# Four PSUM banks for the maxima ahead of the first step, and three new order tables

### Which function is being tuned?

```python
# block 0
q, k, v = (xn @ w + b for each), xn = layer_norm(x, norm_w, norm_b)
att = softmax(q k^T + (1 - mask) * -1e6 over keys)            # per head, 512 x 512
y = att @ v
h = layer_norm(y, ...) * (1 + scale) + shift
x = x + silu(h) @ out_w + out_b
# block 1
xn = layer_norm(x, ...)
q = softmax(xn @ Wq + bq over the 16 features of a head)
k = softmax(masked(xn @ Wk + bk) over tokens)
attn = k^T v;  y = q attn                                     # per head, 16 x 16
h = layer_norm(y, ...) * (1 + scale) + shift
x = x + silu(h) @ out_w + out_b
```

### What does the change do?

The maxima ahead of the first step take four banks in turn (the two of `m_ps` and the two of `s_ps`); the first score products wait for the last reduction of their bank. SyncE waits for the rows of group 0 (`c_in[0]`) before it issues the loads of `embw`. The three tables list their pieces in other places.

```diff
@@ -44,58 +44,58 @@
 
 
 FIRST_PLACES = {
-    0: [[('v', 0)], [], [('ln_next', 0)], []],
-    1: [[('ln_next', 1), ('ls_next', 0)], [], [], []],
-    2: [[], [('v', 1)], [('z_next', 0), ('z_next', 1)], [('c', 1)]],
+    0: [[], [('ln_next', 0)], [('v', 0)], [('ln_next', 1)]],
+    1: [[('ls_next', 0)], [], [('v', 1)], []],
+    2: [[], [], [('z_next', 0), ('z_next', 1)], [('c', 1)]],
     3: [[('zt', 0)], [], [], []],
-    4: [[], [('zt', 1)], [('w_late', 3)], [('w_late', 4), ('ye', 0), ('qk', 0)]],
-    5: [[], [('qk', 1)], [('w_late', 5)], []],
-    6: [[('qk', 2)], [], [], [('c', 2)]],
+    4: [[], [('zt', 1)], [('w_late', 3)], [('ye', 0), ('qk', 0)]],
+    5: [[('w_late', 4)], [('qk', 1)], [], []],
+    6: [[('qk', 2)], [], [('w_late', 5)], [('c', 2)]],
     7: [[('film_rows', 0)], [], [], [('qk', 3)]],
-    8: [[], [('yt', 0)], [('ye', 1)], []],
-    9: [[('w_late', 6)], [('yt', 1), ('w_late', 7)], [('film_rows', 1)], []],
-    10: [[('bias_rows', 0)], [('c', 3)], [], []],
-    11: [[], [], [], [('film_turn', 0)]],
-    12: [[], [('bias_rows', 1)], [('ye', 2)], []],
+    8: [[], [('yt', 0), ('w_late', 6)], [('ye', 1), ('w_late', 7)], [('film_rows', 1)]],
+    9: [[], [('bias_rows', 0)], [], []],
+    10: [[], [('c', 3)], [], [('film_turn', 0)]],
+    11: [[], [('yt', 1)], [], [('bias_rows', 1)]],
+    12: [[], [], [('ye', 2)], []],
     13: [[('yt', 2)], [], [], []],
-    14: [[('bias_turn', 0)], [('c', 0)], [], []],
+    14: [[('bias_turn', 0), ('c', 0)], [], [], []],
     15: [[], [], [], []],
 }
 PLACES = {
-    0: [[], [], [('ye', 3)], [('ln_next', 0), ('yt', 3), ('ln_a', 0), ('ln_a', 1)]],
-    1: [[('ln_next', 1), ('ls_a', 0), ('v', 0)], [('ls_next', 0), ('v', 1)], [], []],
+    0: [[], [('ye', 3)], [], [('yt', 3), ('ln_a', 0), ('ln_a', 1)]],
+    1: [[('ls_a', 0), ('v', 0), ('ln_next', 0)], [('ln_next', 1), ('v', 1)], [('ls_next', 0)], []],
     2: [[], [('z_a', 0), ('z_a', 1)], [], [('film_a', 0), ('z_next', 0), ('c', 1), ('z_next', 1)]],
     3: [[('film_a', 1), ('hi_a', 0)], [('hi_a', 1), ('zt', 0)], [], [('zt', 1)]],
     4: [[('out_a', 0)], [('out_a', 1), ('ln_b', 0), ('ln_b', 1)], [('ls_b', 0)], [('ye', 0), ('qk', 0)]],
-    5: [[('yt', 0)], [('qk', 1)], [], [('z_b', 0), ('z_b', 1)]],
-    6: [[('qk', 2)], [('z1t', 0), ('z1t', 1)], [], [('c', 2)]],
-    7: [[('qv', 0)], [('k1', 0)], [('qk', 3)], [('k1', 1)]],
-    8: [[], [('qv', 1), ('k1e', 0)], [('k1e', 1), ('k1n', 0)], [('qv', 2), ('ye', 1)]],
-    9: [[('qv', 3)], [('yt', 1)], [], [('softmax_q', 0)]],
-    10: [[('k1t', 1), ('k1t', 0)], [('c', 3)], [('q1t', 0), ('q1t', 1)], []],
+    5: [[], [('qk', 1)], [], [('z_b', 0), ('z_b', 1), ('yt', 0)]],
+    6: [[('qk', 2)], [('z1t', 0), ('z1t', 1)], [('c', 2)], []],
+    7: [[('qv', 0), ('qk', 3)], [('k1', 0)], [], [('k1', 1)]],
+    8: [[('qv', 1)], [('k1e', 0), ('k1e', 1), ('k1n', 0)], [('qv', 2)], [('ye', 1), ('qv', 3)]],
+    9: [[], [('yt', 1)], [], []],
+    10: [[('softmax_q', 0), ('k1t', 1), ('k1t', 0)], [('c', 3)], [('q1t', 0), ('q1t', 1)], []],
     11: [[('attn', 0)], [], [], [('y1', 0)]],
-    12: [[('y1', 1), ('ln_c', 0), ('ln_c', 1)], [('ls_c', 0)], [], [('ye', 2)]],
+    12: [[('y1', 1), ('ln_c', 0), ('ln_c', 1), ('ls_c', 0)], [], [], [('ye', 2)]],
     13: [[('yt', 2)], [('z_c', 0), ('z_c', 1), ('film_c', 0), ('film_c', 1)], [('hi_c', 0)], []],
     14: [[('c', 0), ('hi_c', 1)], [], [], [('out_c', 0)]],
     15: [[('out_c', 1)], [], [], []],
 }
 LAST_PLACES = {
-    0: [[], [], [('ye', 3)], [('yt', 3), ('ln_a', 0), ('ln_a', 1)]],
-    1: [[('ls_a', 0), ('v', 0)], [('v', 1)], [], []],
+    0: [[], [('ye', 3)], [], [('yt', 3), ('ln_a', 0), ('ln_a', 1), ('ls_a', 0)]],
+    1: [[('v', 0)], [('v', 1)], [], []],
     2: [[], [('z_a', 0), ('c', 1)], [('z_a', 1)], [('film_a', 0)]],
     3: [[('film_a', 1), ('hi_a', 0)], [('hi_a', 1)], [], []],
-    4: [[('out_a', 0)], [('out_a', 1), ('ln_b', 0), ('ln_b', 1)], [('ls_b', 0)], [('ye', 0)]],
-    5: [[('yt', 0)], [], [], []],
-    6: [[('z_b', 0), ('z_b', 1)], [('c', 2)], [('z1t', 0), ('z1t', 1)], []],
-    7: [[('qv', 0)], [], [('k1', 0)], [('k1', 1)]],
-    8: [[('qv', 1)], [('k1e', 0), ('k1e', 1), ('k1n', 0)], [('qv', 2)], [('ye', 1), ('qv', 3)]],
+    4: [[('out_a', 0)], [('out_a', 1), ('ln_b', 0), ('ln_b', 1)], [], [('ye', 0)]],
+    5: [[('ls_b', 0), ('yt', 0)], [], [], []],
+    6: [[], [('c', 2)], [('z_b', 0), ('z_b', 1)], [('z1t', 0), ('z1t', 1)]],
+    7: [[], [('qv', 0)], [('k1', 0)], [('k1', 1)]],
+    8: [[('qv', 1), ('k1e', 0)], [('k1e', 1), ('k1n', 0)], [('qv', 2)], [('ye', 1), ('qv', 3)]],
     9: [[('yt', 1)], [], [('softmax_q', 0)], []],
-    10: [[('k1t', 1), ('k1t', 0)], [('c', 3)], [('q1t', 0), ('q1t', 1)], []],
-    11: [[('attn', 0)], [], [('y1', 0)], [('y1', 1)]],
-    12: [[('ln_c', 0), ('ln_c', 1)], [], [], [('ye', 2), ('ls_c', 0)]],
-    13: [[('yt', 2)], [('z_c', 0), ('z_c', 1), ('film_c', 0), ('film_c', 1)], [('hi_c', 0)], []],
+    10: [[('k1t', 1), ('k1t', 0)], [('c', 3)], [('q1t', 0), ('q1t', 1)], [('attn', 0)]],
+    11: [[('y1', 0), ('y1', 1)], [('ln_c', 0), ('ln_c', 1)], [], []],
+    12: [[], [], [], [('ls_c', 0), ('ye', 2)]],
+    13: [[], [('yt', 2), ('z_c', 0), ('z_c', 1), ('film_c', 0), ('film_c', 1)], [('hi_c', 0)], []],
     14: [[('hi_c', 1)], [], [], []],
-    15: [[('out_c', 0)], [('out_c', 1)], [], []],
+    15: [[('out_c', 0), ('out_c', 1)], [], [], []],
 }
 NEXT = ("zt", "qk", "ln_next", "ls_next", "z_next")
 OWN = ("v", "c", "ye", "yt")
@@ -222,8 +222,19 @@
 
 
         M_COUNT = H * TT
+        START_MAXIMA = HG * TT + 4
+
+
         M_BANK = [i % M_BANKS for i in range(M_COUNT - 1)] + [1]
-        M_AGO = [next(a for a in range(1, M_COUNT) if M_BANK[i - a] == M_BANK[i]) for i in range(M_COUNT)]
+        M_START = [(m_ps + s_ps)[i % (M_BANKS + 2)] for i in range(START_MAXIMA)]
+
+        def maximum_bank(b, i):
+            return M_START[i] if b == 0 and i < START_MAXIMA else m_ps[M_BANK[i]]
+
+        def maximum_ago(b, i):
+            same = [a for a in range(1, M_COUNT * b + i + 1) if
+                    maximum_bank((M_COUNT * b + i - a) // M_COUNT, (M_COUNT * b + i - a) % M_COUNT) is maximum_bank(b, i)]
+            return same[0] if same else None
 
         VW = DH + 1
         v_heads = v_aug[:, :, 0:H * VW].rearrange("p t (h d) -> p t h d", d=VW)
@@ -343,8 +354,6 @@
             return ap.rearrange("p (g h d) -> p g d h", g=G, h=HG)
 
         FILM_STEPS = 11
-        START_MAXIMA = HG * TT + 4
-
         def maxima_at(b, k, place):
 
 
@@ -517,6 +526,7 @@
 
             for g in range(3):
                 fill_group(0, g, True)
+            sp.wait_ge(c_in[0], 32)
             for i, w in enumerate((emb_w0, emb_w1)):
                 sp.dma_start(embw[:, i, :, :], w.rearrange("(c p) n -> p c n", p=P)).then_inc(emb_in, 16)
             for i, v in enumerate((out_b0, out_b1)):
@@ -1129,7 +1139,7 @@
 
                     dve.wait_ge(S["c_mm"], at("c_mm", b, g - 1))
                 dve.wait_ge(S["m_mm"], at("m_mm", b, TT * h + t + 1))
-                dve.tensor_reduce(negmax[:, g % 2, TT * j + t:TT * j + t + 1], m_ps[M_BANK[TT * h + t]][:, :], AX.X,
+                dve.tensor_reduce(negmax[:, g % 2, TT * j + t:TT * j + t + 1], maximum_bank(b, TT * h + t)[:, :], AX.X,
                                   ALU.max, negate=True).then_inc(S["m_red"], 1)
 
             def step(b, k, first, last):
@@ -1388,10 +1398,17 @@
                 if t == 0 and j == 0:
                     pe.wait_ge(fill[h // HG], 160 * (b + 1))
                 i = TT * h + t
-                if not (isinstance(b, int) and M_COUNT * b + i < M_AGO[i]):
-
-                    pe.wait_ge(S["m_red"], at("m_red", b, i - M_AGO[i] + 1))
-                pe.matmul(m_ps[M_BANK[TT * h + t]][:, :], qs[g][0:ROWS_SCORE, j, P * t:P * t + P],
+                ago = maximum_ago(b, i)
+                if ago is not None:
+
+                    pe.wait_ge(S["m_red"], at("m_red", b, i - ago + 1))
+                elif maximum_bank(b, i) is s_ps[0]:
+
+                    pe.wait_ge(S["qk_lo"], 2)
+                elif maximum_bank(b, i) is s_ps[1]:
+
+                    pe.wait_ge(bias_set, 5)
+                pe.matmul(maximum_bank(b, i)[:, :], qs[g][0:ROWS_SCORE, j, P * t:P * t + P],
                           ks[g][0:ROWS_SCORE, j, :], start=True, stop=True).then_inc(S["m_mm"], 1)
 
             def scores(b, k, j):
@@ -1400,7 +1417,10 @@
                 g, c = k // TT, k % TT
                 if c == 0 and j == 0:
                     pe.wait_ge(c_in[g % 2], 32 * (2 * b + g // 2 + 1))
-                if not (isinstance(b, int) and 64 * b + HG * k + j < 2):
+                if isinstance(b, int) and 64 * b + HG * k + j < 2:
+
+                    pe.wait_ge(S["m_red"], max(i for i in range(START_MAXIMA) if M_START[i] is s_ps[j]) + 1)
+                else:
 
                     pe.wait_ge(S["exp"], at("exp", b, HG * k + j - 1))
                 pe.matmul(s_ps[j % 2][:, :], ks[g][0:ROWS_SHIFTED, j, P * c:P * c + P],
```

### What did one profiled run look like?

One profiled execution on the slowest core, in us unless ns is written; L12 is line 12 of the kernel. 1 busy time (PEld: TensorE's weight loads), 2 busy tenths in 40 slices (PEclk: granted clock), 3 DMA queues, 4 the chain that ended last, 5 costly groups with the idle time before them and its releaser, 6 DMA issues.

```text
span 467.1 us, 6615 instructions
## 1 busy us (share of the span) xinstructions
PE 419.2 (90%) x2149; PEld 260.4 (56%) x2149; DVE 337.7 (72%) x784; ACT 267.0 (57%) x496; POOL 100.2 (21%) x215
## 2 busy tenths in 40 slices
PE   7775999999979999969889999699989996889887
PEld 4462455544536666635556676356456662467766
DVE  7766889878777887747868777757877843187574
ACT  4400587646686758565595676575856777520502
POOL 5890220000062600031252400220432002221000
PEclk9966799999999999979989999979999997989997
DMA  5547200412410032112500050203200000120001
GB/s 185 174 146 248 92 4 1 139 49 92 147 58 3 1 97 89 47 47 79 173 3 1 4 180 5 93 2 126 80 1 1 1 3 1 45 69 0 0 2 45
DMA packets 22256, 29.58 MB, mean 63 GB/s; under 512 B 3327, under 2 KB 12362, under 8 KB 22222
## 3 DMA queue, kind: packets, MB, share of 16 engines
q1 hardware_dynamic: 20462, 27.57, 18.2%
q10 hardware_dynamic: 1664, 1.59, 1.1%
q0 software_dynamic: 96, 0.00, 0.0%
HBM read 9.75 MB, written 2.10 MB: 25 GB/s over the span
## 4 chain that ended last, share of the span: by engine, by line
PE 69%; DVE 14%; ACT 6%; issue 4%; DMA 3%; POOL 3%; SPq 0%; ACTq 0%; DVEq 0%
PE w_ps L1226 16%; PE m_ps L1394 13%; PE y_ps L1422 12%; PE s_ps L1406 10%; PE w_ps L1248 5%; DVE negmax L1132 5%; PE y_ps L1210 3%; DVE stats_last L883 2%; PE w_ps L1335 2%; ACT probs L798 1%; ACT zn L770 1%; PE s_ps L1226 1%; PE m_ps L1226 1%; PE w_ps L1346 1%; DMA q_stack<-crow_lo 1%
## 5 line engine op out<-in xcount | busy, mean ns | idle before, releaser
L1132 DVE TENSOR_REDUCE negmax<-m_ps 128x1 f32<-128x512 f32 x256 | 170.4, 685 | 67.3 <-PE m_ps L1394 66.2
L798 ACT ACTIVATE probs<-s_ps 128x512 f32<-128x512 f32 x256 | 147.4, 598 | 100.2 <-PE s_ps L1406 99.1
L1394 PE MATMUL m_ps<-k_stack,q_stack 126*128 126x512 f32 x256 | 121.7, 481 | 12.5 <-DVE negmax L1132 8.7
L1406 PE MATMUL s_ps<-q_stack,k_stack 128*128 128x512 f32 x256 | 105.9, 419 | 5.4 <-DMA q_stack<-crow_lo 2.8
L1394 PEld LDWEIGHTS m_ps<-k_stack,q_stack 126*128 126x128 f32 x256 | 50.9, 200 | 83.2 <-DVE negmax L1132 60.2
L1422 PE MATMUL y_ps<-probs,v_aug 128*32 128x512 f32 x512 | 72.1, 631 | 0.0
L1406 PEld LDWEIGHTS s_ps<-q_stack,k_stack 128*128 128x128 f32 x256 | 50.3, 198 | 17.9 <-ACT probs L798 7.7
L550 POOL TENSOR_TENSOR newton_last<-rstd_last 128x4 f32<-128x4 f32 x27 | 5.3, 198 | 219.6 <-DVE rstd_last L899 218.2
L1248 PE MATMUL w_ps<-ident,zn 128*128 128x128 f32 x88 | 20.3, 339 | 12.8 <-ACT zn L770 9.3
L1248 PEld LDWEIGHTS w_ps<-ident,zn 128*128 128x128 f32 x88 | 12.5, 161 | 21.6 <-issue 10.5
L1210 PE MATMUL y_ps<-ones_two 128*128 128x512 f32 x90 | 23.7, 420 | 0.0
(11 more groups left out here) (256 smaller groups left out, 678.9 us busy)
## 6 DMA issues: line engine op xcount, KB each, us to landing
q_stack<-qk_hi SPq DMA_DIRECT2D x32, 128.0 KB
q_stack<-qk_lo SPq DMA_DIRECT2D x32, 128.0 KB
k_stack<-qk_hi SPq DMA_DIRECT2D x32, 128.0 KB
k_stack<-qk_lo SPq DMA_DIRECT2D x32, 128.0 KB
x_res<-in_x SPq DMA_DIRECT2D x4, 512.0 KB, 3.7
out<-x_res SPq DMA_DIRECT2D x3, 512.0 KB, 2.9
x_in<-in_x ACTq DMA_DIRECT2D x2, 512.0 KB, 3.9
embw<-in_L_cond_emb_w SPq DMA_DIRECT2D x1, 1024.0 KB, 5.8
```

Source lines behind the costliest of these rows:

```text
L798: act.activation(probs[:, k % 2, j, :], s_ps[j % 2][:, :], ACT.Exp).then_inc(S["exp"], 1)
L1132: dve.tensor_reduce(negmax[:, g % 2, TT * j + t:TT * j + t + 1], m_ps[M_BANK[TT * h + t]][:, :], AX.X, ALU.max, negate=True).then_inc(S["m ...
L1394: pe.matmul(m_ps[M_BANK[TT * h + t]][:, :], qs[g][0:ROWS_SCORE, j, P * t:P * t + P], ks[g][0:ROWS_SCORE, j, :], start=True, stop=True).the ...
L1406: pe.matmul(s_ps[j % 2][:, :], ks[g][0:ROWS_SHIFTED, j, P * c:P * c + P], qs[g][0:ROWS_SHIFTED, j, :], start=True, stop=True).then_inc(S[" ...
```

### How fast was the old version?

| what | before |
|---|---|
| time, median of 3 (us) | 467.38 (467.08 to 467.57) |
| profiled execution: its time / its span (us) | 468.81 / 467.1 |
| PE (TensorE) busy | 419.2 us, 90% |
| DVE (VectorE) busy | 337.7 us, 72% |
| ACT (ScalarE) busy | 267.0 us, 57% |
| POOL (GpSimd) busy | 100.2 us, 21% |
| PE busy from 0 to 30 us, granted clock | 21.76 of 30 us, 0.87 |
| PE busy from 30 to 50 us, granted clock | 14.82 of 20 us, 0.67 |
| PE busy from 160 to 260 us, granted clock | 92.71 of 100 us, 0.95 |
| PE busy from 430 to 467 us, granted clock | 30.09 of 37 us, 0.94 |

### What was predicted before the run?

The prediction took the kernel at its start to be bound by a chain, not TensorE's throughput. Start 4.3 us and tables 1.5 us gave 467.4 - 4.3 - 1.5 = 461.6 us, range 458.2 to 465.0.

### What happened to the run time?

The edit saved 1.7% of the run time.

The kernel after takes 459.35 us (median of 4, 459.02 to 459.91) against 467.48 us (467.08 to 469.06): 8.1 us less, ratio 0.983, interval 0.981 to 0.986. The profiled execution took 459.65 us, its span is 457.9 us.

The account below looks back on a forecast made before the run.

Parts of the forecast that it names:

- both of its terms: The start, first score product 4.3 us earlier, and the order tables, 1.5 us less in sum.
- The main cause: Start, before the first score product: four banks and held-back embw loads bring that product 4.3 us earlier.
- The banks' part: Sixteen start reductions: 10.4 us of work took 13.2; four banks let TensorE run ahead, counted 1.5 of these 2.8 us.
- The loads' part: Start: crow_lo queues behind two embw loads; holding them back saves up to 3.5 us, counted 2.8 as four reductions then bound.
- That the start's gain would reach the end: After the first score product TensorE is nearly always busy, so the 4.3 us should reach the end; delaying embw costs nothing.
- The tables' part: Batches: statistics ahead of a 0.67 us reduction save some 0.6 us in each of two; with other moves 1.5 us.
- the 0.3: Order tables: all moved pieces other than the earlier statistics of step 12, counted together as 0.3 us.
- The way to the other side: Three batch turns: bunched statistics and products open 2 us more wait each, start gain partly lost: about 469 us; slower 0.05.

### Why was the prediction right, and where its sizes were off?

The prediction was 461.6 us, faster, with 458.2 to 465.0 as range. Measured were 459.35 us. Its direction and its main reason were right; both of its terms were too small, and within each one step failed.

**The main cause** is the start, before the first score product. With the new start alone (four PSUM banks for the maxima ahead of the first step, and the two 1 MB `embw` loads held back until the two 8 KB rows, `crow_hi` and `crow_lo`, which the first score product needs, have landed) and the old tables the kernel took 460.66 us, 6.1 us less than before, of the 8.1 us that the whole change measured. In its trace the first score product follows the first maximum product after 15.58 us instead of 21.09; with the whole change after 15.25. Only four executions were timed, and their interval is 3 to 9 us.

**The banks' part** was put at 1.5 us by the reductions: two banks made TensorE and VectorE wait in turn. From the first maximum product to the end of the sixteenth reduction the trace shows 14.03 us before, 12.24 with the new start alone and 11.76 with the whole change, 1.8 to 2.3 us less (three more traces with two banks and the loads sent at once have 13.2 to 14.2). VectorE's idle time in between fell from 2.8 us to 1.4 and 0.9. So the mechanism was right and the size a little small. Its reason for counting only 1.5 of the 2.8, TensorE's low clock, held for only a part of the way: the granted clock was at its low level (1.2 GHz) up to 29.7 us in the kernel after and at the full 2.4 GHz from there to 36.5. What the prediction did not say is that this is worth little by itself: with four banks and the loads sent at once the kernel took 465.97 us, only 0.8 us less, because the rows then waited 6.6 us for their landing instead of 5.4.

**The loads' part** was put at 2.8 us, cut down from the 3.5 us by which the transfer was too long, with the reason that the four remaining reductions would then bound the first step. That is the step that failed. In the kernel after the last maximum product ahead of the first score product ended at 39.13 us, and the third of the four remaining reductions, which frees the score product's bank, at about 39.5; the score product still waited for its rows until 39.95. So the rows bounded it, if only by half a microsecond, and not the reductions. From the issue of the last row to the score product it is 1.92 us instead of 5.47: the whole 3.5 us were saved. A cut would have been nearer with two banks, though for another reason: there the score product stood right behind the last maximum product, 2.50 us behind the issue of the row; that kernel, with the loads alone held back, took 463.53 us, 3.2 us less. The parts need one another: by the medians 3.2 + 0.8 = 4.0 us apart and 6.1 together, and from the first maximum to the first score product 3.65 + 0.82 = 4.5 us apart and 5.5 together. The medians' intervals are too wide to show this by times alone (the new start's gain lies between 3 and 9 us), but the traces show what holds the score product in each case: the landing of the rows where the banks alone were changed, the last maximum product where the loads alone were held back.

**That the start's gain would reach the end** was right: with the new start alone the kernel was 5.96 us ahead at the start of batch 2 and 6.1 us in the time. The loads of `embw` were late for nobody: with them held back, batch 1 took 71.99 us against 72.18.

**The tables' part** was put at 1.5 us, 1.2 of it by the earlier statistics of step 12 in two batches and 0.3 by all other moves. Measured with the new tables alone it was 2.5 us. The step that failed is the 0.3. The moves in steps 0 to 10 of the middle table, which the prediction lumped into this small rest, gave 1.5 us by themselves (interval 0.8 to 2.8), and every trace with them has steps 0 to 11 of each of the two middle batches 1.3 us or more shorter than any trace without: the statistics of the next batch stood ahead of this batch's, and with them behind, this batch's zn starts 1.15 us sooner and steps 1 and 2 are 0.9 us shorter; that it is this one of the moves is read from the trace's order, it was not run by itself. The step 12 move alone gave 0.7 us with an interval from 0.7 us more to 1.2 us less, so neither nothing nor the forecast 1.2 is ruled out. Its size per batch was put at 0.6 us by a reduction of 0.67 us that stood ahead of the statistics (ahead of their rest, as it turned out: the first of them, at 195.33, ran before it); the way from there to the product on zn became 0.45 us shorter in the trace, as the wait for zn shrank by 1.05 us but a wait of TensorE for a reduction just ahead grew from 0.92 to 2.01. In the last batch the new table gives 0.7 us back. How the rest of the tables' 2.5 us divides over the first and last table was not tried. On top of the new start the tables are worth 1.3 us by the medians (460.66 to 459.35), but two of the four executions without them took 458.96 and 459.02 us, so these runs alone don't show it.

**The way to the other side**, bunched statistics that open new waits at the batch turns, is visible as the wait that grew from 0.92 to 2.0 us. With the new tables alone TensorE's waits for reductions and exps grew by 4.7 us in all and those for zn fell by 3.5, and the kernel was 2.5 us faster all the same, as TensorE's busy time was 5.2 us shorter in that trace. So the forecast sign held, but not because waiting went away; how much of the shorter busy time is the order's doing and how much the clock's stays open.

### What carries over to other kernels?

Before a small transfer that a chain waits for, look at what large transfers are still under way, on any queue: if the consumer of the large one is far off, let its issue wait for the small one. Judge two cures on one chain together, because each alone can only uncover the other's wait (first score product 3.65 and 0.82 us sooner apart, 5.5 together). A shorter wait is not yet a shorter time: compare TensorE's idle and busy time and its granted clock over the whole trace. When statistics of two users share an engine, put first those whose consumer comes first, and see whether a shortened wait has only moved to the product ahead of it.

### What did the runs show of the hardware that was not expected?

The 8 KB transfer of the last row took 1.9 us (once 2.5) with nothing large under way and 5.4 to 6.6 us behind two 1 MB loads on another engine's queue, and landed within 0.8 us of the second of those. The Trainium skill, page "DMA: Bandwidth & Descriptors", section "Queues, rings and completion order", says that the increment of a semaphore lands only after every earlier write of that DMA engine, across its queues. The landing times here fit that and fit plain queueing of the data as well; no run here tells them apart.

The granted clock around the first step differs between the kernels. The windows of the kernel before and then of the kernel after, 24.5 to 46.5 and 46.5 to 53 us:

```profile
core 0: us, PE busy (x) PEld busy (x) DVE busy (x) ACT busy (x) POOL busy (x), PEclk, DMA share, GB/s
24.50:46.50 22.00, 15.67 (x51) 10.01 (x52) 14.12 (x23) 1.68 (x4) 10.49 (x6) 0.66 0.61 205
46.50:53.00 6.50, 6.50 (x18) 3.62 (x21) 5.20 (x10) 3.59 (x6) 0.00 (x0) 0.52 0.01 3
```

```profile
24.50:46.50 22.00, 19.10 (x72) 12.84 (x72) 18.71 (x34) 5.66 (x11) 10.43 (x6) 0.73 0.53 183
46.50:53.00 6.50, 5.69 (x29) 2.19 (x21) 5.45 (x17) 4.16 (x9) 2.62 (x13) 1.00 0.88 236
```

In the kernel before TensorE worked without a pause from 46.5 to 53 us at 0.52, nearly all of it at 1.2 GHz; in the kernel after, which is further on in its work there, the same stretch has the full 2.4 GHz. The low level itself began earlier, ahead of the wait of 2.81 us: it lasted from 39.1 to 52.7 us in the kernel before and from 36.5 to 43.4 in the kernel after. That costs little behind the first exp: steps 0 to 4 took 23.50 us before and 23.31 with the new start and the old tables, whose clock from 46.5 to 53 us is also full.

The same program's executions differ more than one trace tells: with the new start and old tables four of them spread over 458.96 to 463.67 us, the longer the lower their mean granted clock (0.962, 0.962, 0.955, 0.947). With the one-line change in step 12 the traced execution had a span 3.4 us shorter than the trace of before, while the medians differ by 0.7. And from the first maximum to the first score product, three kernels with an unchanged start took 20.13, 21.41 and 21.45 us, where before itself took 21.09. A difference of a microsecond between two single traces shows where to look, not how much it is worth.
